# Small contractions padded to all 128 rows of TensorE, in a post-norm attention and mixture-of-experts layer

## The edit

Every bf16 matmul with fewer than 128 contraction rows gets operands of 128 rows, of which the added ones are zero (memsets of `dbt16`, `cwT16`, `rs16`, `cwrow0`, and a selection table `sel` loaded with 128 rows, 512 KB in place of 64 KB). The layer norm's sums use a 128 x 128 block of ones, so that the sum comes out on 128 partitions, of which one is read. The broadcast uses that same block of ones against the zero-padded row. All these matmuls now have the same mode, so the drains between them and their neighbours go. Number and free size of the matmuls stay. At the start of the program come two memsets, a wait of the GpSimd queue for one of them, and one more transfer (`onesq`) on the channel of `cmask`.

```diff
@@ -153,7 +153,8 @@
     consts[:, 1] = EPS
     consts[:, 2] = 1.0
     consts[:, 4] = 7.0
-    sel = np.zeros((16, NCH * 128), np.float32)
+    onesq = np.ones((128, 128), np.float32)
+    sel = np.zeros((128, NCH * 128), np.float32)
     for c in range(NCH):
         sel[c, c * 128:c * 128 + 64] = 1.0
         sel[8 + c, c * 128 + 64:(c + 1) * 128] = 1.0
@@ -164,7 +165,8 @@
     shared = dict(wqk=wqk, bqk=bqk, wv=wv, bv=bv, wproj=wproj, bproj=bproj,
                   rwt=rwt, rbr=rbr, wg=wg, gub=gub, wd=wd, dbt=dbt,
                   cc=cc, ss=ss, cmask=cmask, ident=ident,
-                  onesc=onesc, onesr=onesr, consts=consts, sel=sel)
+                  onesc=onesc, onesr=onesr, consts=consts, sel=sel,
+                  onesq=onesq)
     per_core = []
     for b in range(x.shape[0]):
         m = dict(shared)
@@ -204,14 +206,14 @@
             cast_toks[m], sq_toks[m] = _ln_cast(nc, E, acc, bf16buf, sq16,
                                                 consts, tt, m, ready[m],
                                                 prev_apply, bstride)
-    E.mode(("mm", "k128m1", "bf16"))
+    E.mode(("mm", "k128", "bf16"))
     for m in range(NCH):
         E.w("pe", cast_toks[m], sq_toks[m])
-        pe.matmul(pstat[0:1, 0:512], onesc[:, 0:1], bf16buf[:, bsl(m)],
+        pe.matmul(pstat[:, 0:512], onesc[:, 0:128], bf16buf[:, bsl(m)],
                   start=(m == 0), stop=(m == NCH - 1))
     mm2 = None
     for m in range(NCH):
-        mm2 = pe.matmul(psq[0:1, 0:512], onesc[:, 0:1],
+        mm2 = pe.matmul(psq[:, 0:512], onesc[:, 0:128],
                         sq16[:, m * 512:(m + 1) * 512],
                         start=(m == 0), stop=(m == NCH - 1))
     tok_stat = E.tk(mm2, "pe")
@@ -300,7 +302,8 @@
     onesc_i = I("onesc", (128, 1))
     onesr_i = I("onesr", (1, 128))
     consts_i = I("consts", (128, 8))
-    sel_i = I("sel", (16, NCH * 128))
+    sel_i = I("sel", (128, NCH * 128))
+    onesq_i = I("onesq", (128, 128))
     out = nc.dram_tensor("out", [D, T], F32, kind="ExternalOutput").ap()
     ys_d = nc.dram_tensor("ys_d", [130, 32 * 512], BF16).ap()
     x1_d = nc.dram_tensor("x1_d", [128, NCH * T], BF16).ap()
@@ -324,20 +327,25 @@
         rbr_row = a(nc.sbuf_tensor("rbr_s", [1, NEXP], F32))
         gubs = a(nc.sbuf_tensor("gubs_s", [128, NEXP * 16], F32))
         gub7 = a(nc.sbuf_tensor("gub7_s", [128, NEXP * 16], F32))
-        dbt16 = a(nc.sbuf_tensor("dbt16_s", [NEXP, D], BF16))
+        dbt16 = a(nc.sbuf_tensor("dbt16_s", [128, D], BF16))
+        onesq16 = a(nc.sbuf_tensor("onesq_s", [128, 128], BF16))
         cmask = a(nc.sbuf_tensor("cmask_s", [128, 128], BF16))
         onesc = a(nc.sbuf_tensor("onesc_s", [128, 1], BF16))
         onesr = a(nc.sbuf_tensor("onesr_s", [1, 128], BF16))
         onesrf = a(nc.sbuf_tensor("onesrf_s", [1, 128], F32))
         consts = a(nc.sbuf_tensor("consts_s", [128, 8], F32))
         rbrep = a(nc.sbuf_tensor("rbrep_s", [128, NEXP], F32))
-        cwT16 = a(nc.sbuf_tensor("cwT16", [NEXP, T], BF16))
+        cwT16 = a(nc.sbuf_tensor("cwT16", [128, T], BF16))
 
         t_bqk = E.dma("dy4", bqk[:], bqk_i)
         t_bproj = E.dma("dy3", bproj[:], bproj_i)
         t_rwt = E.dma("dy2", rwt[:], rwt_i)
         t_rbr = E.dma("dy1", rbr_row[:], rbr_i)
-        t_dbt = E.dma("dg0", dbt16[:], dbt_i)
+        tok_zpad = E.tk(dve.memset(dbt16[:], 0.0), "dve")
+        tok_zcw = E.tk(dve.memset(cwT16[:], 0.0), "dve")
+        E.w("dg", tok_zpad)
+        t_dbt = E.dma("dg0", dbt16[0:NEXP, :], dbt_i)
+        t_oq = E.dma("dg1", onesq16[:], onesq_i)
         t_cm = E.dma("dg1", cmask[:], cmask_i)
         t_oc = E.dma("dg2", onesc[:], onesc_i)
         t_or = E.dma("dg2", onesr[:], onesr_i)
@@ -743,9 +751,9 @@
             srow16 = [b3p(nc.sbuf_tensor(f"srow16_{i}", [16, 512], BF16))
                       for i in range(2)]
             srf = [b3p(nc.sbuf_tensor(f"srf{i}", [16, 512], F32)) for i in range(2)]
-            rs16 = [b3p(nc.sbuf_tensor(f"rs16_{i}", [16, 512], BF16))
+            rs16 = [b3p(nc.sbuf_tensor(f"rs16_{i}", [128, 512], BF16))
                     for i in range(2)]
-            sel16 = b3p(nc.sbuf_tensor("sel16", [16, NCH * 128], BF16))
+            sel16 = b3p(nc.sbuf_tensor("sel16", [128, NCH * 128], BF16))
             ptmp = [b3p(nc.sbuf_tensor(f"ptmp{i}", [128, 512], F32)) for i in range(2)]
             sq16 = b3p(nc.sbuf_tensor("sq16", [128, NCH * 512], BF16))
             srBs2 = [b3p(nc.sbuf_tensor(f"srB{i}", [1, 512], F32)) for i in range(2)]
@@ -760,6 +768,7 @@
             E.w("dy", *E.bar())
             E.w("dsc", *E.bar())
             t_sel = E.dma("dg0", sel16[:], sel_i)
+            rs_z = [E.tk(dve.memset(rs16[i][:], 0.0), "dve") for i in range(2)]
             QWP = 2 * NCH * 128
             t_wp4 = [E.dma(("dg0", "dg1", "dg2", "dy4")[p],
                            wproj16[:, p * QWP:(p + 1) * QWP],
@@ -832,10 +841,12 @@
                                                  AF.Exp, bias=consts[0:16, 3:4],
                                                  scale=-1.0), "act")
                     rf_toks[par] = tok_rf
-                    E.w("dve", tok_rf)
-                    tok_rs = E.tk(dve.tensor_copy(rs16[par][:], srf[par][:]), "dve")
+                    E.w("dve", tok_rf, rs_z[par])
+                    tok_rs = E.tk(dve.tensor_copy(rs16[par][0:16, :],
+                                                  srf[par][:]), "dve")
+                    E.mode(("mm", "k128", "bf16"))
                     rs_toks[par] = tok_rs
-                    E.mode(("mm", "k16", "bf16"))
+
                     norm_toks = {}
                     for c in range(NCH):
                         cp = c % 2
@@ -911,7 +922,7 @@
                                               x1bv[:, 4:8, :])
                     row_toks_ln[tt] = _ln_stats(nc, E, acc, x1b16, sq16,
                                                 srBs[tt], srCs[tt],
-                                                onesc, consts, tt, bias_tok,
+                                                onesq16, consts, tt, bias_tok,
                                                 pstat, psq, prev_norm,
                                                 cast_toks=ln_casts, sq_toks=ln_sqs)
                 tok_n, pm_ = _ln_apply(nc, E, acc, x1b16, srBs[3], srCs[3],
@@ -1048,8 +1059,8 @@
                                       cwtm[:, ti * 8:(ti + 1) * 8], ident[:, 0:128])
                     tr_tok = E.tk(tr, "pe")
                 E.w("dve", tr_tok)
-                tok_cwT16 = E.tk(dve.tensor_copy(cwT16[:], prt3[0:NEXP, 0:2048]),
-                                 "dve")
+                tok_cwT16 = E.tk(dve.tensor_copy(cwT16[0:NEXP, :],
+                                                 prt3[0:NEXP, 0:2048]), "dve")
                 E.w("pe", tok_cwT16)
 
         dbias_ev = {}
@@ -1063,7 +1074,7 @@
             asb = [b5(nc.sbuf_tensor(f"as16_{i}", [128, NCH * 512], BF16))
                    for i in range(2)]
             cwb = b5(nc.sbuf_tensor("cwb16", [128, T], BF16))
-            cwrow0 = b5(nc.sbuf_tensor("cwrow0", [1, T], BF16))
+            cwrow0 = b5(nc.sbuf_tensor("cwrow0", [128, T], BF16))
             cwrow = [cwrow0, cwrow0]
             sg_t = [b5(nc.sbuf_tensor(f"sgt{i}", [128, 512], BF16)) for i in range(2)]
             srB2s2 = [b5(nc.sbuf_tensor(f"srB2_{i}", [1, 512], F32))
@@ -1097,8 +1108,9 @@
             E.w("dg", *E.bar())
             E.w("dsc", *E.bar())
             E.w("dy", *E.bar())
-            E.w("dg", tok_cwT16)
-            t_cwrow = [E.dma("dg0", cwrow[0][:], cwT16[0:1, :]), None]
+            tok_crz = E.tk(dve.memset(cwrow0[:], 0.0), "dve")
+            E.w("dg", tok_cwT16, tok_crz)
+            t_cwrow = [E.dma("dg0", cwrow[0][0:1, :], cwT16[0:1, :]), None]
 
             def load_wg(e, war=None):
                 if war is not None:
@@ -1191,7 +1203,7 @@
                     casts, sqs = tail_casts[s]
                     E.w("pe", *[t for t in war if t is not None])
                     rows2[s] = _ln_stats(nc, E, acc, ycast, sqali,
-                                         srB2s[s], srC2s[s], onesc, consts,
+                                         srB2s[s], srC2s[s], onesq16, consts,
                                          s, None, pstat, psq, None, bstride=512,
                                          cast_toks=casts, sq_toks=sqs)
 
@@ -1226,14 +1238,14 @@
                 for k, (e, tt) in enumerate(pairs):
                     ep = e % 2
                     if tt == 0:
-                        E.mode(("mm", "k1", "bf16"))
-                        E.w("pe", t_cwrow[ep], t_or, tok_cwb_prev)
+                        E.w("pe", t_cwrow[ep], t_oq, tok_cwb_prev)
                         for wv_ in range(2):
                             mmc = None
                             for hh in range(2):
                                 mmc = pe.matmul(
-                                    pcw[:, hh * 512:(hh + 1) * 512], onesr[0:1, :],
```

(13 more changed lines are left out.)

## The computation

```python
x = L0_attn_x                                   # (8, 2048, 1024), f32
x = layernorm(x + attention(x))                 # 16 heads of 64, rotary, causal, output projection
x = layernorm(x + moe(x))

def moe(h):
    scores = h @ router_w.T + router_b          # 8 experts
    vals, idx = top_k(scores, 2)
    vals = softmax(vals)
    cw = sum(one_hot(idx, 8) * vals[..., None], axis=1)
    for e in range(8):                          # every expert on every token
        g = h @ gate_up_w[e].T + gate_up_b[e]
        gate, up = g[:, ::2], g[:, 1::2]
        a = clip(gate, -7, 7) * sigmoid(1.702 * gate) * (clip(up, -7, 7) + 1)
        out = out + (a @ down_w[e].T + down_b[e]) * cw[:, e:e+1]
```

## Where the time went without the edit

| what | value |
|---|---|
| time, median of 3 runs | 2428.2 us (2425.4 to 2454.56) |
| time of the profiled execution | 2429.35 us |
| its span, slowest core | 2427.8 us |
| mean granted TensorE clock, that core | 0.910 of full speed |
| TensorE matmul busy | 2052.7 us (85%) |
| VectorE busy, ScalarE busy | 930.9 us (38%), 940.5 us (39%) |
| matmuls of 1, 8 and 16 contraction rows in bf16 (L1234, L1261, L847) | 32 each |
| granted clock at the first expert boundary, 1095 to 1113 us | 0.62 |
| granted clock over 700 to 720 us, in the first projection tile | 0.69 |
| DMA over 680 to 700 us, before the first projection tile | busy 0.92, 261 GB/s |

### Profiler output for the unedited kernel

How to read it: one execution, slowest core, us unless ns; L and a number is a source line. 1 busy time by engine, 2 the same in 40 slices (tenths; PEclk the granted TensorE clock), 3 DMA queues, 4 the chain that set the end, 5 groups by cost and what they waited for, 6 DMA issues and landing times.

```text
span 2427.8 us, 26156 instructions; the slowest of 8 cores (2421.0 to 2427.8 us)
## 1 busy us (share of the span) xinstructions
PE 2052.7 (85%) x8635; PEld 866.2 (36%) x8806; DVE 930.9 (38%) x1981; ACT 940.5 (39%) x1336; POOL 160.7 (7%) x247
## 2 busy tenths in 40 slices
PE   6995676777746756999999999999999999999975
PEld 2442222222211212443443443444444444444431
DVE  2106323232025533444444444444443444434356
ACT  2233666666623522332332332332333333333531
POOL 1001221211110100000000000000000000000100
PEclk9997888888767877998998999998999999999986
DMA  6300111111054024101301201202113003101002
GB/s 154 50 7 14 33 29 27 27 28 28 9 145 119 18 71 139 70 18 44 113 18 53 104 25 64 86 35 65 75 35 120 20 35 122 36 18 53 18 33 106
DMA packets 39721, 137.40 MB, mean 57 GB/s; under 512 B 5708, under 2 KB 19405, under 8 KB 30630
## 3 DMA queue, kind: packets, MB, share of 16 engines
q1 hardware_dynamic: 27412, 83.95, 10.9%
q0 software_dynamic: 9632, 47.04, 6.3%
q10 hardware_dynamic: 2546, 4.72, 0.6%
HBM read 115.76 MB, written 16.84 MB: 55 GB/s over the span
## 4 chain that ended last, share of the span: by engine, by line
PE 73%; ACT 8%; DVE 7%; issue 5%; DMA 4%; POOL 2%; DVEq 0%; ACTq 0%; SPq 0%; POOLq 0%
PE pg L1289 19%; PE pu L1297 18%; PE pd L1141 17%; ACT attAB L656 6%; PE pq L447 3%; PE pp L867 3%; PE psy L678 3%; PE pv L468 2%; POOL attAB L664 2%; DVE acc L262 2%; PE psab L645 2%; DVE acc L259 2%; PE psy L685 2%; DMA wqk<-wqk 1%; PE psab L639 1%
## 5 line engine op out<-in xcount | busy, mean ns | idle before, releaser
L1310 ACT ACTIVATE sgt<-pg,gubs_s 128x512 bf16<-128x512 f32 x256 | 176.0, 687 | 938.0 <-PE pu L1297 906.2
L1289 PE MATMUL pg<-x1sl,wg 128*128 128x512 bf16 x1997 | 491.8, 386 | 12.4 <-DMA wg<-wg 5.6
L1141 PE MATMUL pd<-as,wd 128*128 128x512 bf16 x2014 | 483.7, 381 | 13.0 <-DVE acc L1151 10.4
L1297 PE MATMUL pu<-x1sl,wg 128*128 128x512 bf16 x2008 | 486.7, 383 | 2.1
L656 ACT ACTIVATE attAB<-psab,consts_s 128x1024 bf16<-128x1024 f32 (+1 forms) x320 | 302.2, 984 | 190.1 <-PE psab L645 185.8
L1325 DVE TENSOR_SCALAR gct<-gct 128x512 bf16<-128x512 bf16 x256 | 75.3, 294 | 767.4 <-ACT uct L1318 767.3
L1289 PEld LDWEIGHTS pg<-x1sl,wg 128*128 128x128 bf16 x2048 | 202.2, 99 | 261.6 <-issue 27.7
L1141 PEld LDWEIGHTS pd<-as,wd 128*128 128x128 bf16 x2048 | 201.2, 98 | 256.9 <-issue 18.2
L1297 PEld LDWEIGHTS pu<-x1sl,wg 128*128 128x128 bf16 x2048 | 202.5, 99 | 249.0 <-issue 13.2
L678 PE MATMUL psy<-attAB,vaug 128*65 128x512 bf16 (+1 forms) x320 | 125.0, 391 | 139.5 <-POOL attAB L664 86.2
L1151 DVE TENSOR_TENSOR acc<-acc,pd 128x512 f32<-128x512 f32 x256 | 174.2, 681 | 9.2 <-PE pd L1141 9.2
(11 more groups left out here) (152 smaller groups left out, 1273.2 us busy)
## 6 DMA issues: line engine op xcount, KB each, us to landing
x1sl<-x_d SPq DMA_DIRECT2D x30, 1024.0 KB
wg<-wg SPq DMA_DIRECT2D x8, 2048.0 KB
wg<-wg POOLq DMA_DIRECT2D x8, 2048.0 KB, 17.8
wd<-wd POOLq DMA_DIRECT2D x14, 1024.0 KB, 6.1
out<-acc SPq DMA_DIRECT2D x29, 256.0 KB, 2.0
qswp<-qkraw SPq DMA_DIRECT2D x56, 128.0 KB
ys_d<-ytst SPq DMA_DIRECT2D x64, 65.0 KB
xsl<-x_t POOLq DMA_DIRECT2D x4, 1024.0 KB, 10.2
```

Of the source, the lines that this page charges most:

```text
L1141: mmd = pe.matmul(pd[dp][:, 0:512], wdb[:, (m2_ * NCH + hc_) * 128:(m2_ * NCH + hc_ + 1) * 128], asb[tp_][:, hc_ * 512:(hc_ + 1) * 512], s ...
L1289: mmg = pe.matmul(pg[hp][:, 0:512], wgb[ep][:, (hc * NCH + c) * 128:(hc * NCH + c + 1) * 128], x1sl[k % 2][:, c * 512:(c + 1) * 512], star ...
L1297: mmu = pe.matmul(pu[hp][:, 0:512], wgb[ep][:, ((hc + 8) * NCH + c) * 128: ((hc + 8) * NCH + c + 1) * 128], x1sl[k % 2][:, c * 512:(c + 1) ...
L1310: tok_sg = E.tk(act.activation(sg_t[hp][:], pg[hp][:], AF.Sigmoid, bias=gubs[:, bg:bg + 1], scale=1.702), "act")
```

## Timing with the edit

The kernel needs nearly the same time, 0.39% less.

The changed kernel takes 2419.68 us (median of 42 runs) beside 2428.69 us for the kernel before (42 runs). The ratio is 0.9961, 95% interval 0.9953 to 0.9970: about 9 us, or 0.4%, faster. On both sides some runs had one die at a lower clock and took up to 14% longer; the ratio leaves them out.

A forecast was written before the change was run, and what follows sets the result against it. The experts' stage was taken as bound by TensorE, which stops for VectorE at seven inner boundaries. Gains of 10, 4 and 4 us, 18 less 6.5 of costs, gave about 11 us, taken as 9: 2419 us, within 2404 to 2434.

The forecast's parts named there:

- The mechanism of the padding: At the seven inner expert boundaries: padded matmuls keep the clock up or restore it early, about 2.5 us each, 18 us for seven.
- Where the clock gain lies: Clock gain counted as 10 us at the four expert boundaries with bias matmuls only, and 4 us in the four projection tiles.
- the clock term: Less time at half clock from padded matmuls: 10 us at four expert boundaries plus 4 us in four projection tiles.
- The drains: Drains dropped before an expert's first matmul and elsewhere: at most about 0.4 us each at eleven places, 4 us.
- The start: At the program's start: one more transfer that its neighbour waits for delays TensorE's first real matmul by about 3 us.
- The broadcast row's zeroing: Zeroing the 2048 columns of the broadcast row costs 1.7 us, by the rate of the 16896-column memset.
- The larger selection table: 448 KB more to load where the DMA engines are 0.92 busy at 261 GB/s, costing 1.7 us.
- The rival: Clock falls because TensorE idles, returns only after dense matmuls whatever their rows: 2431 us, not faster; no separate chance given.
- 6.5 us of costs: Costs on the path: about 3 us at the start, 1.7 us zeroing the broadcast row, 1.7 us for the selection table.

## Looking back

### Why the prediction was right, and where its terms were wrong

The forecast was 9 us faster (2419 us, range 2404 to 2434); 9.0 us were measured, ratio 0.9961 (0.9953 to 0.9970). The main cause of the gain is what TensorE does where one expert follows another: with the padding and without the drains, the part from the first gate matmul to the end fell from 1486.2 to 1472.0 us. With both undone it took 1485.1 us; with the drains alone put back 1479.9, with the padding alone undone 1479.0. So dropping the drains is worth 6 to 8 us and the padding 5 to 7 us, each somewhat more when the other is there too. Of the 14 us, 9 are the clock under the new expert's own matmuls: the same 8 gate and 8 up matmuls, summed over the seven boundaries, took 40.8 us before and 31.8 us after.

- **The mechanism of the padding was right, its place inside a boundary less so.** The step was: the granted clock falls to 0.50 after the stop for VectorE, and padded matmuls keep it up or bring it back before the expert's own matmuls begin. At the third and fourth boundary the clock fell later (5.7 to 6.0 us after the first broadcast matmul, 2.6 to 4.1 before), at the fifth not at all. Where it had fallen, it always came back under the new expert's own matmuls: 1.5 to 4.7 us into them, and 2.7 to 6.0 us before. That the rows matter was shown with 12 extra matmuls in each stop: with one row each, the stage stayed at 1471.6 us; with 128 rows each and the same 512 columns it took 1467.3 us, and the clock fell at none of the last three boundaries. The rows don't decide alone. In the changed kernel the last three boundaries run the same instructions with the same stop, and yet on all eight cores the clock stayed up at the fifth, fell 2.6 to 2.8 us after the first broadcast matmul at the sixth and 3.9 us after it at the seventh. What tells them apart stays open, so the sizes above hold for this kernel's timing.
  The Trainium skill, "TensorE: Matmul & The Clock Gate", section "Part 1: The HAM clock gate", says that the clock is gated by how busy TensorE has recently been. The traces agree that it falls after a stop, but they show that being busy with one-row matmuls doesn't hold it up here.
- **Where the clock gain lies was partly wrong.** The step counted 10 us at the four boundaries that have bias matmuls and 4 us in the four projection tiles. At the boundaries, the fifth, which has no bias matmuls, gained most, 11.2 to 8.0 us. The projection tiles gained nothing: from the last attention matmul to the first router matmul the time was 205.0 us before and 205.7 after, and the clock came back 2.3 to 5.9 us into the projection matmuls before and 2.7 to 6.0 us after. There, the 16-row matmuls run two at a time between VectorE's multiplies, and filling their rows with zeros didn't raise the clock. The 14 us of the clock term were 9, all at the boundaries between experts, and the padding alone is worth 5 to 7 of the stage's gain.
- **The drains were undersized.** The step gave them 0.4 us each at eleven places, 4 us. Put back alone, or dropped alone, they are worth 6 to 8 us. The step read the price from the issue time of 0.43 us; from the start of the matmul pair before the drain to the first gate matmul it was 1.61 us with the drain and 0.98 without, so 0.63 us, about 4 us at seven boundaries. The rest is the clock: without the drains the new expert's first 16 matmuls, summed over the boundaries, took 0.9 us less with small matmuls (39.6 to 38.7 us) and 4.1 us less with padded ones (35.9 to 31.8 us). Why the drain acts on the clock stays open. The Trainium skill, "TensorEngine Tiling (Array Packing)", section "Key Properties", says that changing the tiling mode drains TensorE. Here one-row matmuls followed 128-row ones without the kernel's explicit drain and without those issue times; whether they differ in tiling mode no run here shows.
- **The start was undersized.** The step took one more landing wait, 3 us. Measured: the first Q matmul went from 21.5 to 26.4 us. The step missed that the queue also waits for the memset (1.3 us later), and that the wait already there gets longer (2.71 to 3.37 us). With the loads of the down bias and of the block of ones moved behind the first loads of x and weights, the first Q matmul is at 22.2 us and the kernel takes 2416.22 us, ratio to the kernel before 0.9929 where the changed kernel has 0.9961.
- **The broadcast row's zeroing was not on the path.** The step charged 1.7 us. The memset takes 1.76 us, but the first gate matmul waits for its weights anyway, and that wait shrank from 5.0 to 3.2 us (median of the cores); from the router's last matmul to the first gate matmul it was 19.4 us before and 18.2 after. The larger selection table was charged with 1.7 us; with it loaded but the small matmuls and drains back, the projection part took 205.1 us beside 205.0, so it cost next to nothing.
- **The rival was half right.** It had the clock fall with the stop and come back only under dense matmuls, whatever their rows, and 2431 us. The second was seen wherever the clock had fallen, though no run tried dense matmuls of few rows for it. The first is not enough: with 12 one-row matmuls in the stop TensorE hardly stood idle and the clock fell all the same, with 12 of 128 rows it stayed up at three boundaries.

So the sum came out right with terms that were not, and that is partly luck: 14 us of clock and 4 of drains were, undone one by one, 5 to 7 for the padding and 6 to 8 for the drains, and 6.5 us of costs were about 5. That it hit 9.0 us to the tenth is luck outright, since the sum gave about 11 and the forecast took off 2 as a guess.

### What to carry to other kernels

Where TensorE stops for another engine and the profile's granted clock falls to 0.50 behind the stop, the bill is the matmuls after it (3.62 us in place of 1.89 for eight), and full-row work in the stop can buy it back (here at two of the six boundaries where it still fell, 4 us in all, and only where no half-idle stretch follows the stop); since one-row matmuls take the same time as 128-row ones (0.60 beside 0.59 us for a pair), zero padding of operands that lie in SBUF anyway is free on TensorE. Price the setup of such padding apart: put its memsets and loads behind the first loads that the path waits for, or, as here, 5 of 14 us are given back. And undo the parts of a change one by one even when the total is as forecast: a right sum can hide several wrong terms.

### What the runs showed of the hardware

- Twelve back-to-back matmuls with one contraction row kept TensorE busy for 2.76 to 3.08 us of a stop and left the granted clock as if nothing had run; twelve with 128 rows, most of them zeros, kept it at full speed over the stop, and at the last three boundaries for good. The stage's median was 1471.6 and 1467.3 us.
- Once fallen, the granted clock stayed at 0.50 through the full-row bias matmuls, which came in pairs 1.53 us apart with waits for VectorE between them, and through the padded denominator matmuls; it came back 1.5 to 4.7 us into the dense gate and up matmuls and 2.7 to 6.0 us into those of the projection.
- The explicit drain showed mostly 0.22 us of issue time before the broadcast and 0.43 us before the first gate matmul; from start to start the latter cost 0.63 us (1.61 beside 0.98 us).
- The same instructions with the same stop met different clocks: at the fifth, sixth and seventh boundary of the changed kernel it stayed up, fell after 2.6 to 2.8 us and fell after 3.9 us, alike on all eight cores.
